# Maxima of four heads at once, value products in one call, and other PSUM banks in a sixteen-head attention

### What is the reference?

```python
def _L1_xattn_ref(x, context, Wq, bq, Wk, bk, Wv, bv, Wo, bo):
    q = x @ Wq.T + bq
    k = context @ Wk.T + bk
    v = context @ Wv.T + bv
    q, k, v = (each reshaped to B, 256, NUM_HEADS, HEAD_DIM)
    attn = jnp.einsum('bihd,bjhd->bhij', q, k) * SCALE
    attn = jax.nn.softmax(attn, axis=-1)
    out = jnp.einsum('bhij,bjhd->bihd', attn, v)
    return out @ Wo.T + bo
...
    x = x + _L1_xattn_ref(_layernorm(x, axis=-1), ctx_768, ...)
    x = x + _L1_ffn_ref(_layernorm(x, axis=-1), ...)
```

### What does the change do?

- `max_scores` makes the scores of four heads of a chunk over a pair of banks (0 and 1, or 2 and 3) in every second slot, and one reduction of 128 x 1024 gives their maxima: 32 of each in place of 64.
- Both halves of the keys of `head_values` are issued one after the other in one slot; before they were in two neighbouring slots with scores between them.
- Scores for exp go to banks 4 and 5, outputs of four heads to bank 6 (half used), and all of the tail and the transposes of the maxima to bank 7.
- ScalarE copies outputs per four heads, 128 x 256, 16 times (before per eight heads, 128 x 512, 8 times); each `head_values` waits for the copy before. The first four heads of each second batch go to a second buffer (`rk`, free by then).
- The tail moves by one slot; the second chunk of a batch follows 7 slots after the first (before 6). Transposes of maxima move by one slot and wait for what shares bank 7.

```diff
@@
-TAIL_AT = {"transposes": 22, "division": 22, "normed transposes": 24, "normed copy": 24,
-           "output": 26, "residual": 26}
-TAIL_STEP = 6
+TAIL_AT = {"transposes": 21, "division": 21, "normed transposes": 23, "normed copy": 23,
+           "output": 25, "residual": 25}
+TAIL_STEP = 7
 TAIL_LAST = {6: dict(zip(TAIL_AT, (65, 65, 66, 66, 67, 67))),
              7: dict(zip(TAIL_AT, (66, 66, 67, 67, 68, 68)))}
-NORMED_BANK = [7] * 7 + [4]
+TAIL_BANK = [7] * 7 + [4]
 STATISTICS, NORMALISE, NORM_T, NORMED, OPERANDS = (48, 68), (49, 70), (54, 70), (54, 70), (54, 71)
 ROUTER_LOGITS, ROUTER_SUB, ROUTER_EXP, ROUTER_CHOICES = (56, 72), (56, 72), (57, 73), (58, 73)
@@
         def sems(name, n):
             return [sem(f"{name}{i}") for i in range(n)]
-        bank = [ctx.enter_context(nc.psum_tensor(f"bank{i}", [P, 512], F32)) for i in range(8)]
+        pair = [ctx.enter_context(nc.psum_tensor(f"pair{i}", [P, 1024], F32)) for i in range(2)]
+        bank = [pair[i // 2][:, i % 2 * 512:i % 2 * 512 + 512] for i in range(4)] + [
+            ctx.enter_context(nc.psum_tensor(f"bank{i}", [P, 512], F32)) for i in range(4, 8)]
         ident = sb("ident", [P, P])
@@
         nm1, nmr, rden = (score[:, :, :].rearrange("p c e -> p (c e)")[:, i * P:(i + 1) * P]
                           .rearrange("p (c h) -> p c h", c=NC) for i in range(3))
         nmp = sb("nmp", [P, NC, 2, 3, NH // 2], BF16)
+        oun_next = rk[:, 0:4, :, :, :].rearrange("p g c e k -> p (g c e k)").bitcast(F32)
         nmT = [xg[0:24, i, :, :].rearrange("p j d -> p (j d)").bitcast(BF16) for i in range(2)]
         prob1 = work.rearrange("p (r n) -> p r n", r=NPROB)
         qf, oun, onrm, onT = qbuf, qbuf, vbuf, kbuf
@@
         NT = 2 * E1 * NF
+        def attended(hg):
+            if hg % 8 == 4:
+                return oun_next
+            return oun[:, hg % 4 * TB:(hg % 4 + 1) * TB]
+
         def query_rest(b):
             return (ra, rb)[b // 2][:, b % 2 * TB:(b % 2 + 1) * TB]
@@
             def maxima_parts(k):
                 cs, h8 = slice(2 * (k // 2), 2 * (k // 2) + 2), slice(k % 2 * 8, k % 2 * 8 + 8)
-                pool.wait_ge(a_max, 8 * (k + 1))
+                pool.wait_ge(a_max, 4 * (k + 1))
                 chained(pool.tensor_copy(nmp[:, cs, k % 2, 0, :], nm1[:, cs, h8]))
                 chained(pool.tensor_tensor(out=nmr[:, cs, h8], in0=nm1[:, cs, h8],
                                            in1=nmp[:, cs, k % 2, 0, :], op=ALU.subtract))
@@
             a.wait_ge(ln_tsb, 8)
             a.wait_ge(q1_f, NB)
-            for i in (5, 6):
-                a.copy(bank[i][:, :], view(zero[:, :], (0, 512))).then_inc(a_zero, 1)
+            a.copy(bank[6][:, :], view(zero[:, :], (0, 512))).then_inc(a_zero, 1)
             for s in range(SLOTS):
                 m, e = s, s - LAG
-                if m % 8 == 3 and 1 <= m // 8 <= 2 * NB:
+                if m % 8 == 4 and 1 <= m // 8 <= 2 * NB:
                     k = m // 8 - 1
                     a.wait_ge(a_nmTp, k + 1)
-                    a.copy(nmT[k % 2][:, batch(k // 2)], bank[4][0:24, :].bitcast(BF16)[:, 0:TB]
+                    a.copy(nmT[k % 2][:, batch(k // 2)], bank[7][0:24, :].bitcast(BF16)[:, 0:TB]
                            ).then_inc(a_nmT, 1)
                 for h2 in range(2):
                     if e == NORMED[h2]:
@@
                     a.wait_ge(a_ST, e + 1)
                     if e >= NPROB:
                         a.wait_ge(a_O, (e - NPROB) // 4 + 1)
-                    a.activation(prob1[:, e % NPROB, :], bank[2 + e % 2][:, :],
+                    a.activation(prob1[:, e % NPROB, :], bank[4 + e % 2][:, :],
                                  ACT.Exp).then_inc(a_exp, 1)
-                for o in range(2 * NB):
-                    if e == min(8 * o + 12, NB * NH):
-                        a.wait_ge(a_O, 2 * o + 2)
-                        if o >= 2:
-                            a.wait_ge(a_oT, 2 * (o // 2))
-                        a.copy(oun[:, half(o % 2)], bank[5 + o % 2][:, :]).then_inc(a_oun, 1)
+                for hg in range(4 * NB):
+                    if e == min(4 * hg + 8, NB * NH):
+                        a.wait_ge(a_O, hg + 1)
+                        if hg >= 4 and hg % 4:
+                            a.wait_ge(a_oT, 2 * (hg // 4))
+                        elif hg >= 8:
+                            a.wait_ge(a_oT, 2 * (hg // 4) - 2)
+                        a.copy(attended(hg), bank[6][:, 0:TB]).then_inc(a_oun, 1)
                 c = tail_chunk("normed copy", e)
                 if c is not None:
                     a.wait_ge(a_onTp, c + 1)
-                    a.copy(onT[:, chunk(c)], bank[NORMED_BANK[c]][:, 0:P]).then_inc(a_onT, 1)
+                    a.copy(onT[:, chunk(c)], bank[TAIL_BANK[c]][:, 0:P]).then_inc(a_onT, 1)
                 n = e - TILE0
                 if not 0 <= n < NT:
@@
                 if step in (2, 3):
                     pe.wait_ge(v1_sb, step - 1)
                 if step == 8:
-                    pe.wait_ge(a_max, NB * NH)
+                    pe.wait_ge(a_max, NB * NH // 2)
                 for i, c in enumerate(LN_CHUNKS[step]):
                     ins = pe.transpose(bank[LN_BANK[step]][:, chunk(i)], xn[:, c, :], ident[:, :])
                 ins.then_inc(ln_tps, 1)
@@
-            transposed = {"maxima": 0, "outputs": 0}
-
-            def max_scores(m):
-                b, hp, i = m // NH, m % NH // 2, m % 2
-                if m >= 2:
-                    pe.wait_ge(a_max, m - 1)
-                if m % NH == 0:
+            transposed = {"maxima": 0, "outputs": 0, "normed": 0, "residual": 0}
+
+            def max_scores(u):
+                b, hq, i = u // 8, u % 8 // 2, u % 2
+                if u >= 2:
+                    pe.wait_ge(a_max, u - 1)
+                if u % 8 == 0:
                     pe.wait_ge(qs_in[b], 48)
-                for j in range(2):
-                    h = 2 * hp + j
-                    ins = mm(bank[m % 2][:, j * KV:(j + 1) * KV], qs[:, b, h, chunk(i)],
+                for j in range(4):
+                    h = 4 * hq + j
+                    ins = mm(pair[u % 2][:, j * KV:(j + 1) * KV], qs[:, b, h, chunk(i)],
                              ks[:, h, batch(b)])
                 ins.then_inc(a_S, 1)
@@
                 pe.wait_ge(a_nmp, k + 1)
                 if transposed["outputs"]:
                     pe.wait_ge(a_on, transposed["outputs"])
+                if transposed["normed"]:
+                    pe.wait_ge(a_onT, transposed["normed"])
+                if transposed["residual"]:
+                    pe.wait_ge(x3_sb, transposed["residual"])
                 transposed["maxima"] += 1
                 for i in range(2):
-                    ins = pe.transpose(bank[4][0:24, :].bitcast(BF16)[:, chunk(i)],
+                    ins = pe.transpose(bank[7][0:24, :].bitcast(BF16)[:, chunk(i)],
                                        nmp[:, 2 * (k // 2) + i, k % 2, :, :].rearrange(
                                            "p j h -> p (j h)"),
                                        identb[:, :])
@@
                 if e >= 2:
                     pe.wait_ge(a_exp, e - 1)
                 for kc in range(2):
-                    ins = mm(bank[2 + e % 2][:, kc * TB:(kc + 1) * TB],
+                    ins = mm(bank[4 + e % 2][:, kc * TB:(kc + 1) * TB],
                              ks[:, h, chunk(2 * b + kc)], qs[:, b, h, :])
                 ins.then_inc(a_ST, 1)
@@
                 b, g4 = hg // 4, hg % 4
                 if hg == 0:
-                    pe.wait_ge(a_zero, 2)
+                    pe.wait_ge(a_zero, 1)
                 pe.wait_ge(a_exp, 4 * hg + 4)
-                if hg >= 4 and g4 % 2 == 0 and kc == 0:
-                    pe.wait_ge(a_oun, hg // 2 - 1)
+                if hg >= 1 and kc == 0:
+                    pe.wait_ge(a_oun, hg)
                 for i in range(4):
                     h = 4 * g4 + i
-                    ins = mm(bank[5 + g4 // 2][32 * i:32 * i + VW,
-                                               (g4 % 2) * TB:(g4 % 2 + 1) * TB],
+                    ins = mm(bank[6][32 * i:32 * i + VW, 0:TB],
                              vaug[:, 2 * b + kc, h, :],
                              prob1[:, (4 * hg + i) % NPROB, kc * TB:(kc + 1) * TB],
                              start=(kc == 0), stop=(kc == 1))
@@
             def output_transposes(c):
                 b, i = c // 2, c % 2
-                pe.wait_ge(a_oun, 2 * b + 2)
+                pe.wait_ge(a_oun, 4 * b + 4)
                 pe.wait_ge(a_nmT, transposed["maxima"])
-                if c >= 1:
-                    pe.wait_ge(a_on, c)
+                if 1 <= c < NC - 1:
+                    pe.wait_ge(x3_sb, c)
+                if c == NC - 1:
+                    pe.wait_ge(a_exp, NB * NH - 1)
                 transposed["outputs"] += 1
                 for g4 in range(4):
-                    at = g4 * TB + i * P
```

(46 more changed lines are left out.)

### What did one profiled run look like?

How to read it: one execution, slowest core, us unless ns; L and a number is a source line. 1 busy time by engine, 2 the same in 40 slices (tenths; PEclk the granted TensorE clock), 3 DMA queues, 4 the chain that set the end, 5 groups by cost and what they waited for, 6 DMA issues and landing times.

```text
span 364.9 us, 6240 instructions
## 1 busy us (share of the span) xinstructions
PE 309.2 (85%) x2260; PEld 209.5 (57%) x2260; DVE 251.8 (69%) x576; ACT 194.1 (53%) x355; POOL 133.9 (37%) x150
## 2 busy tenths in 40 slices
PE   2996586859888888986579999999998999999995
PEld 0575224447667777874114455544665777777763
DVE  2676997344655564439398778754679988998876
ACT  1463142112443234442144777776977888888881
POOL 5682488653134319334323510110102733353100
PEclk9998787559999999999555999999999999999998
DMA  6962470255554554320614300030000111000001
GB/s 211 276 240 87 109 150 15 33 39 135 139 65 115 133 135 31 102 73 21 122 18 98 67 1 5 3 112 8 0 2 0 57 60 57 0 3 0 1 3 57
DMA packets 12634, 25.38 MB, mean 70 GB/s; under 512 B 2051, under 2 KB 5403, under 8 KB 12347
## 3 DMA queue, kind: packets, MB, share of 16 engines
q1 hardware_dynamic: 11323, 22.22, 21.4%
q0 software_dynamic: 1024, 2.10, 6.6%
q10 hardware_dynamic: 256, 0.66, 0.6%
HBM read 20.94 MB, written 3.93 MB: 68 GB/s over the span
## 4 chain that ended last, share of the span: by engine, by line
PE 60%; DVE 20%; ACT 6%; DMA 5%; issue 4%; POOL 3%; another core or an unknown queue 1%; SPq 0%; DVEq 0%; POOLq 0%; ACTq 0%
PE bank L765 52%; PE bank L977 3%; DVE pbuf L1414 2%; DVE score L1613 2%; DVE xn L1284 2%; DMA x<-in_x 1%; PE bank L965 1%; DMA big<-q_parts 1%; DMA xg<-normalised,slot_token 1%; POOL xg L510 1%; POOL rstd L458 1%; DVE st L1271 1%; PE bank L915 1%; ACT ctxT L648 1%
## 5 line engine op out<-in xcount | busy, mean ns | idle before, releaser
L765 PE MATMUL bank<-frbuf,splits 128*128 128x512 f32 x384 | 95.7, 399 | 1.3 <-DVE frbuf L1659 0.9
L765 PEld LDWEIGHTS bank<-frbuf,splits 128*128 128x128 f32 x384 | 69.7, 188 | 21.2 <-issue 5.3
L1659 DVE TENSOR_TENSOR frbuf<-pbuf,frbuf 128x512 fp32r<-128x512 f32 x64 | 53.0, 836 | 11.3 <-ACT pbuf L759 10.6
L1613 DVE TENSOR_REDUCE score<-bank 128x2 f32<-128x512 f32 x64 | 42.2, 687 | 14.8 <-PE bank L765 13.9
L755 ACT ACTIVATE frbuf<-bank,biases 128x512 fp32r<-128x512 f32 x64 | 44.2, 691 | 13.0 <-PE bank L765 9.7
L510 POOL DMA_INDIRECT xg<-normalised,slot_token x32 | 33.2, 1037 | 47.5 <-DVE slot_token L1434 40.2
L731 ACT ACTIVATE pbuf<-bank 128x512 f32<-128x512 f32 x64 | 37.1, 598 | 15.9 <-PE bank L765 15.6
L759 ACT ACTIVATE pbuf<-bank,biases 128x512 f32<-128x512 f32 x64 | 43.7, 683 | 0.0
L1440 DVE CAST splits<-bank 128x1024 fp32r<-128x1024 bf16 x16 | 19.6, 1225 | 31.5 <-PE bank L765 21.5
L765 PE MATMUL bank<-ks,big 128*128 128x256 bf16 x128 | 29.7, 324 | 6.7 <-DVE score L1613 3.7
L765 PE MATMUL bank<-splits,frbuf 128*128 128x512 f32 (+1 forms) x144 | 32.0, 373 | 0.8 <-ACT frbuf L676 0.8
(11 more groups left out here) (197 smaller groups left out, 513.0 us busy)
## 6 DMA issues: line engine op xcount, KB each, us to landing
big<-in_w SPq DMA_DIRECT2D x8, 704.0 KB
ew<-in_ew SPq DMA_DIRECT2D x16, 256.0 KB, 3.5
big<-in_w SPq DMA_DIRECT2D x8, 352.0 KB
ks<-k_parts SPq DMA_DIRECT2D x4, 512.0 KB, 7.9
k_parts<-parts SPq DMA_DIRECT2D x2, 768.0 KB, 5.0
big<-q_parts SPq DMA_DIRECT2D x8, 192.0 KB
x<-in_x SPq DMA_DIRECT2D x1, 512.0 KB, 5.5
k_parts<-parts SPq DMA_DIRECT2D x1, 512.0 KB, 2.8
```

The source lines that it names most:

```text
L765: return pe.matmul(out_, lhsT, rhs, start=start, stop=stop, skip_group_check=True)
L1613: v.tensor_reduce(nm1[:, c, 2 * hp:2 * hp + 2], bank[m % 2][:, :].rearrange("p (h k) -> p h k", h=2), X, ALU.max, negate=True).then_inc(a_ ...
L1659: v.tensor_tensor(out=actl[:, n % NA, :], in0=act[:, n % 4, :], in1=acth[:, n % NA, :].bitcast(F32), op=ALU.subtract).then_inc(f_lo, 1)
```

### How long did it take before?

| | |
|---|---|
| time, median of 3 | 366.39 us (366.11 to 366.65) |
| profiled execution: time, span | 366.68 us, 364.9 us |
| TensorE matmul busy | 309.2 us (85% of the span) |
| VectorE busy | 251.8 us (69%) |
| ScalarE busy | 194.1 us (53%) |
| GpSimd busy | 133.9 us (37%) |
| share of TensorE in the chain of waits | 60% |
| VectorE row maxima (L1613), 64 of them | 42.2 us, first starts at 180.5, last at 236.4 |
| ScalarE exponentials (L731), 64 of them | 37.1 us, first starts at 195.0, last at 251.9 |
| mean granted TensorE clock | 0.913 |

### Faster or slower?

The edit hardly moved the run time (+0.5%).

The changed kernel takes 368.89 us (median of 15, 367.28 to 369.82), the kernel before, run beside it, 366.98 us (366.02 to 367.60). The ratio is 1.005, 95% interval 1.0034 to 1.0066: 1.9 us slower, where 363.2 us was forecast. The profiled execution took 367.95 us, with a span of 366.2 us against 364.9 before. So the two traces show 1.3 of the 1.9 us. The executions of the changed kernel fall into two groups, seven of 367.3 to 368.1 and eight of 368.9 to 369.8 us; the profiled one belongs to the faster.

What follows compares the result with a forecast made beforehand. Once exponentials run, TensorE was taken to bound the attention; before that, VectorE's reductions. 366.4 - 3.0 (merged call) - 1.2 (wide reduction) - 1.0 (reduction waits) + 2.0 (residual waits) = 363.2 us, range 360.5 to 366.0.

Steps and rivals of the forecast that it cites:

- the stage ahead of the exponentials: Maxima running alone, paced by VectorE's reductions: about eight wide reductions on the path were to save 1.2 us.
- the gain of the merged value call: Attention on TensorE: one pair of shape changes fewer per four heads, 0.22 x 16 = 3.5 us, counted as 3.0 us saved.
- The price of a change of shape: TensorE switching between score products and value calls in the attention: estimated at about 0.11 us per change.
- TensorE's waits for the reductions: Full stretch of the attention: TensorE's small waits for reductions should mostly go, saving about 1 us.
- the waits for the residual addition: Bank 7, maxima's transposes at e = 26 and 42 wait for the previous slot's residual: 1.0 us each, 2.0 us added.
- the price of sixteen smaller copies: ScalarE's output copies: sixteen smaller ones cost it some 1 us more, off the path.
- The strongest way to the other side: ScalarE's exponentials unfed, then rushed: four heads lose 0.4 us, not win 0.2; with two waits about 369 us; slower: 0.13.

### Why was the prediction wrong?

The forecast was 363.2 us, 3.2 us (0.9%) faster. Measured were 368.89 against 366.98 us, 0.5% slower.

**The main cause: waits that TensorE didn't have before.** The maxima of four heads at once take banks 0 to 3, twice as many as before, and leave single banks for the outputs (6) and for the tail together with the transposes of the maxima (7). More of their users now wait for the one before, and that one stands in the order of another engine. Between the exponentials of heads 16 and 48, where all engines have work, TensorE's busy time fell from 28.96 to 28.30 us and its idle time rose from 0.26 to 3.56 us. Three edits that move an operation in its engine's order and leave the banks, the merge and the wide reduction as they are turned the loss into a gain: the residual addition ahead of the wide reduction gave 367.66 us, the copy of a batch's last four outputs one slot earlier as well 366.45, the first three transposes of the maxima one slot earlier as well 365.79, against 366.96 of the kernel before (ratio 0.9962, 0.9943 to 0.9981). Even then the 32 heads take 29.42 us, where the kernel before takes 29.22: in the traces the gain lies ahead of the exponentials (1.2 us) and behind head 48 (17.35 us to the first gelu of the experts, before 18.19).

Forecast was 3.2 us less, measured 1.9 us more, 5.1 us apart. As an estimate from the measurements below, some 2.5 us of that are the merged call's, 0.9 the residual's, 1.2 the copy's and 0.7 the DMA's, 5.3 in sum.

**Right: the stage ahead of the exponentials.** 1.2 us were forecast there from a wide reduction of about 1225 ns. It took 1220 ns, and from the first reduction to the first exponential it is 14.43 us before (180.53 to 194.96) and 13.23 us after (180.58 to 193.81). That it fits so exactly is in part luck: within these 13.23 us the first scores for the exponentials waited 0.50 us for the DMA of the maxima, which the kernel before doesn't show and the forecast didn't have.

**Wrong: the gain of the merged value call, 3.0 us in the sum.** The price of a change of shape was read rightly: two calls of 0.55 us became 0.98 us, a step of 0.20 us into value products became one of 0.11, and so 16 times some 0.2 us is gone from TensorE's work. The Trainium skill, page "TensorEngine Tiling (Array Packing)", section "Key Properties", says that changing the tiling mode drains TensorE; the trace agrees, with about 0.1 us more at each side of a value call. The step that failed was from work saved on the bounding engine to time saved at the end. TensorE was busy 9.87 of 10 us, but in a slot between value calls it has only 0.44 us of products, where a reduction takes VectorE 0.69 us (0.61 per slot when wide) and an exponential ScalarE 0.60: once those slots stand in a row, the others pace it. The merge alone in the kernel before took 366.32 us against 366.91 (ratio 0.9992, 0.9973 to 1.0011): 0.3 to 0.6 us by ratio or medians, not told from nothing. Its weight loads of the scores waited 17 times for a reduction, 6.1 us, where it had been 7 times, 3.0 us. With the merge undone in the changed kernel the time was 369.69 against 368.89 us, but the traces don't lay this 0.8 us on the merge: the 32 heads took 31.67 us split and 31.86 merged, waits of weight loads for exponentials grew with the merge from 3 to 12, and 0.96 us of what the split kernel's trace is longer had come at a lower granted clock before its first value call, where the two programs are still the same. So the term is some tenths of a microsecond, if anything, and not 3.0.

**About right: TensorE's waits for the reductions, 1 us.** Between heads 16 and 48 the scores for the maxima started late by 0.8 us in sum before and by 0.1 us after, by the starts in the traces; but other waits stood there in their place.

**Undersized: the waits for the residual addition, two of 1.0 us.** The mechanism was as forecast. There are three: the one after the second chunk of the first batch was overlooked, since it lies two slots behind its output product and not one; VectorE, with a reduction of 1.2 us begun late, still hadn't reached the addition. At the other two the reduction ahead of the addition had itself begun late, behind the one before it (the two run from 214.20 for 2.36 us), and nothing of TensorE's stood between its output product and the transposes. By TensorE's starts all three cost 2.9 us. The residual placed ahead of the reduction took the two long gaps from 1.46 to 0.75 us and the time from 368.89 to 367.66 us.

Why other columns of bank 7 would not have done away with this wait no run here shows. The Trainium skill, page "PSUM — Partial Sum Buffer", section "PSUM bank collisions raise a hardware error", says that engines must be kept apart by bank and group of 32 partitions, whichever columns they touch. All eight banks are in use here, so a bank of its own for these transposes wasn't tried.

**Missed: the waits for the copy of the outputs.** The forecast put the price of sixteen smaller copies at 1 us of ScalarE's, off the path. What counts is when the last of a batch is done: it stood behind the exponential of its slot, and the transposes of the outputs, a slot earlier than before, waited 0.63 - 0.11 us for it at three places, 1.6 us. Part of this the kernel before had too: between heads 16 and 48 these transposes start late by 0.4 us before and 1.2 after. Copied a slot earlier, they waited hardly at all (3.0 us of waits in all became 0.3) and the time fell by 1.2 us (367.66 to 366.45).

**Missed: the DMA of the maxima.** Transposing the maxima a slot later starts the three DMAs of each set a slot later; their issue and landing took from 189.82 to 193.12 us for the first set (the chain of waits after: 0.77, 0.67 and 1.77 us). Scores of e = 0, 8 and 16 then waited for them; at e = 8 and 16 the gaps between starts are 0.68 and 0.51 us. The kernel before shows no such wait. A slot back gave 0.7 us (366.45 to 365.79), with intervals that overlap; in the trace only the wait at e = 16, 0.5 us, went away.

**The strongest way to the other side, as it was named**, was ScalarE unfed in the bursts, at 0.4 us lost per group of four heads. The time it gave, 369 us, came true by luck; its mechanism is there, but far smaller. The 32 heads, eight groups of four, took 31.86 us with the calls merged and 31.67 split: 0.02 us lost per group.

**What stays open:** the two traces account for 1.3 of the 1.9 us: 0.8 us within the attention (75.7 to 76.5 us from first reduction to first gelu) and 0.5 us in the experts behind it, whose instructions the change leaves alone but for the banks of their names. From first gelu to the end it is 108.7 us before and 109.2 after, and 108.7 to 109.1 in the six other traces, so this 0.5 us needn't be the change's. Why the changed kernel's executions spread over 2.5 us, with none between 368.1 and 368.9, isn't shown. One candidate is the moment at which the granted clock rises from half to full: 1.3 us after the first exponential in the changed kernel's trace, 1.5 to 5.2 us in the others, and 3.2 us apart between two programs that were the same up to there; but only one execution of each kernel has a trace.

### What carries over to other kernels?

Work saved on the busiest engine is worth its time only if the others can follow: look at the stretch without it and ask what the second engine takes per slot there, and how many buffers the first may run ahead. When buffers are merged to make room, write down for each new pair of users which operation ends the first use and what stands ahead of it in its own engine's order; a 0.28 us addition behind a 1.2 us reduction holds a bank for the sum. Here moving the small operation mended the wait (368.89 to 367.66 us), where moving the transposes to another shared bank only put a worse one in its place (370.75).

### What did the runs show of the hardware that wasn't expected?

A change between full-array scores and value products in column groups costs TensorE about 0.1 us at either side: scores follow each other by 0.11 us, the first value product comes 0.20 us after the scores, and the first score product 0.31 us after the last group of value products, where those follow one another by 0.20. A reduction over two banks in one instruction takes 1220 ns for 1024 elements where one bank takes 687 for 512, so if the time grows evenly with the length, 154 ns of each instruction don't depend on it (an estimate). The mean granted clock from 190 to 200 us was 0.74 with the maxima of four heads at once and 0.55 before, with TensorE busy 8.61 and 9.38 us in those stretches. This isn't an effect of the change: with the value calls split again, which alters nothing before 198.89 us, it was 0.58. The rise came in every trace after the scores for the exponentials had joined, but from 1.3 to 5.2 us after the first exponential.
